# Softmax maxima from row scores, exponentials from transposed scores, projections transposed

**Profile.** One profiled execution on the slowest core, in us unless ns is written; L12 is line 12 of the kernel. 1 busy time (PEld: TensorE's weight loads), 2 busy tenths in 40 slices (PEclk: granted clock), 3 DMA queues, 4 the chain that ended last, 5 costly groups with the idle time before them and its releaser, 6 DMA issues.

```text
span 1917.4 us, 41873 instructions
## 1 busy us (share of the span) xinstructions
PE 1760.3 (92%) x14243; PEld 1487.8 (78%) x14243; DVE 1159.0 (60%) x2424; ACT 845.0 (44%) x2116; POOL 505.7 (26%) x830
## 2 busy tenths in 40 slices
PE   3779999999999987798999999999868999999997
PEld 0458888888888866687888888888746888888885
DVE  1656676676676778475766767677554544454443
ACT  1345555555555565455555555565562110111010
POOL 0442212122122123321221221222221343434342
PEclk8889999999999989899999999999888999999998
DMA  9742403224123141322241231411525111122111
GB/s 331 245 152 68 107 20 93 52 57 109 44 66 86 27 118 45 77 68 53 60 110 44 66 82 29 108 44 33 131 86 181 34 66 64 35 66 66 63 35 44
DMA packets 131627, 156.44 MB, mean 82 GB/s; under 512 B 17522, under 2 KB 83394, under 8 KB 131556
## 3 DMA queue, kind: packets, MB, share of 16 engines
q1 hardware_dynamic: 131556, 155.49, 28.8%
HBM read 88.29 MB, written 16.83 MB: 55 GB/s over the span
## 4 chain that ended last, share of the span: by engine, by line
PE 74%; DVE 10%; issue 5%; ACT 4%; DMA 3%; SPq 2%; POOL 1%; DVEq 0%; ACTq 0%; POOLq 0%
PE ps_t L1035 12%; PE ps_qkv L982 9%; PE ps_s L540 9%; PE ps_qkv L984 8%; PE ps_qkv L983 8%; PE ps_pv L1054 6%; PE ps_s L1023 6%; PE ps_s L501 3%; PE ps_s L503 3%; PE ps_s L502 3%; DVE nmax L1382 2%; DVE probsT L1388 2%; PE ps_pv L1056 1%; PE ps_s L1025 1%; ACT probs L1202 1%
## 5 line engine op out<-in xcount | busy, mean ns | idle before, releaser
L1202 ACT ACTIVATE probs<-ps_s,nmax 128x896 f32<-128x896 f32 (+7 forms) x512 | 380.1, 742 | 301.1 <-DVE nmax L1382 278.6
L1382 DVE TENSOR_REDUCE nmax<-ps_s 128x1 f32<-128x896 f32 (+7 forms) x512 | 384.8, 752 | 80.8 <-PE ps_s L1025 78.3
L982 PE MATMUL ps_qkv<-w_hi,hT_hi 128*128 128x384 f32 x1024 | 390.6, 381 | 10.5 <-DVE w_lo L1358 7.4
L1035 PE MATMUL ps_t<-ident,probs 128*128 128x128 f32 x2304 | 351.3, 278 | 36.2 <-ACT probsT L1209 12.9
L984 PE MATMUL ps_qkv<-w_hi,hT_lo 128*128 128x384 f32 x1024 | 349.4, 341 | 0.0
L983 PE MATMUL ps_qkv<-w_lo,hT_hi 128*128 128x384 f32 x1024 | 348.0, 340 | 0.0
L1518 POOL TENSOR_TENSOR rope_a<-qkv_sb,rope_tab 128x128 f32<-128x128 f32 x256 | 122.9, 500 | 849.4 <-ACT qkv_sb L1184 759.0
L1035 PEld LDWEIGHTS ps_t<-ident,probs 128*128 128x128 f32 x2304 | 276.5, 143 | 60.1 <-issue 17.5
L1388 DVE COPY probsT<-ps_t 128x512 f32<-128x512 f32 (+3 forms) x384 | 238.7, 622 | 128.7 <-PE ps_t L1035 123.8
L1023 PE MATMUL ps_s<-qk_stack 96*128 96x512 f32 (+3 forms) x768 | 263.0, 397 | 24.3 <-DMA qk_stack<-qkT 15.9
L982 PEld LDWEIGHTS ps_qkv<-w_hi,hT_hi 128*128 128x128 f32 x1024 | 201.1, 196 | 21.0 <-issue 15.7
(11 more groups left out here) (173 smaller groups left out, 2687.8 us busy)
## 6 DMA issues: line engine op xcount, KB each, us to landing
qk_stack<-qkT SPq DMA_DIRECT2D x384, 128.0 KB, 2.4
probs<-in_L_wmod_dram SPq DMA_DIRECT2D x5, 2048.0 KB, 8.4
probsT<-in_L_wmod_dram SPq DMA_DIRECT2D x5, 2048.0 KB, 10.8
w_raw<-in_L_attn_wq_dram SPq DMA_DIRECT2D x16, 512.0 KB, 4.3
w_raw<-in_L_attn_wk_dram SPq DMA_DIRECT2D x16, 512.0 KB, 5.6
w_raw<-in_L_attn_wv_dram SPq DMA_DIRECT2D x16, 512.0 KB, 6.6
a_raw<-attn_scratch SPq DMA_DIRECT2D x16, 512.0 KB, 4.8
x<-in_L_attn_x_dram SPq DMA_DIRECT2D x16, 512.0 KB, 3.4
```

What stands on the lines that cost most here:

```text
L982: pe.matmul(ps_qkv[:, 0:3 * P], hh, w_hi[:, kt, :], start=(kt == 0), stop=False)
L1035: mm = pe.transpose(ps_t[r % 2][:, j * P:(j + 1) * P], probs[:, h, (k0 + j) * P:(k0 + j + 1) * P], ident[:, :])
L1202: act.activation(probs[:, h, 0:w], ps_s[n % 2][:, 0:w], ACT.Exp, bias=nmax[:, n:n + 1], scale=1.0, accum_out=sums[:, n:n + 1]).then_inc(ex ...
L1382: dve.tensor_reduce(nmax[:, n:n + 1], ps_s[n % 2][:, 0:w], AX_X, ALU.max, negate=True).then_inc(max_ok, 1)
```

**Starting point.**

| | before |
|---|---|
| profiled execution | 1919.17 us, span 1917.4 us, granted TensorE clock 0.966 of full speed |
| PE (TensorE) busy | 1760.3 us, 92% |
| DVE (VectorE) busy | 1159.0 us, 60% |
| ACT (ScalarE) busy | 845.0 us, 44% |
| POOL (GpSimd) busy | 505.7 us, 26% |
| DMA | 156.44 MB, mean 82 GB/s |

**Task.**

```python
h = layernorm(x) * (1 + ca) + sa
q, k, v = ((h @ w).reshape(b, s, 32, 32) for w in (wq, wk, wv))
q, k = rotary(q), rotary(k)
scores = where(causal, einsum('bqhd,bkhd->bhqk', q, k) / sqrt(32), lowest)
attn = einsum('bhqk,bkhd->bqhd', softmax(scores), v).reshape(b, s, d)
x = x + ga * (attn @ wo)
# then a gated base layer with eight low-rank experts, which the change leaves as it is
```

**Modification.** Attention goes by pairs of heads (32 pairs of 12 key and query tiles). The row scores remain, without the mask, and give the maximum alone: VectorE adds the mask while it reduces. The maxima are turned, rounded, and placed by a DMA as a 97th row under the stacked queries, against a row of -1 under the keys, so that a second product, with the keys on the partitions, comes out less its maximum. ScalarE takes the exponential of that straight into the layout that the product with the values needs; a product with ones gives the sums. The projections come out transposed, 512 tokens wide, and rotary is done on that form; only v is turned. The loops over groups are unrolled.

```diff
-NT = S // P ... HU = GH * NT
+TILES = [(c, kt) for c in range(2) for kt in range(4 * (c + 1))]          # 12 for a pair of heads
+ROWS = [(qt, part, h) for qt in range(NT) for part in range(qt // 4 + 1) for h in range(2)]   # 24
+ROW_SLOTS = {2: 3, 3: 3, 4: 2, 5: 3, 6: 3, 7: 2, 8: 3, 9: 3, 10: 2}
...
 # TensorE
-                    pe.matmul(ps_qkv[:, 0:3 * P], hh, w_hi[:, kt, :], start=(kt == 0), stop=False)
-                    pe.matmul(ps_qkv[:, 0:3 * P], hh, w_lo[:, kt, :], start=False, stop=False)
-                    mm = pe.matmul(ps_qkv[:, 0:3 * P], hl, w_hi[:, kt, :], start=False, stop=(kt == KT - 1))
+                if m0 == 0:
+                    elif 0 < n < 5:
+                        pe.wait_ge(rope_mul, 4 * t + n)
+                for m in range(m0, m1):
+                    mm = pe.matmul(ps_qkv[:, :], w[:, j, kt, :], h[:, kt, cols], start=(m == 0), stop=(m == 3 * KT - 1))
...
-                pe.matmul(ps_s[n % 2][:, w - P:w], ident16[:, :], mask[:, :], start=False, stop=True).then_inc(s_ok, 1)
-                        mm = pe.transpose(ps_t[r % 2][:, j * P:(j + 1) * P], probs[:, h, (k0 + j) * P:(k0 + j + 1) * P],
-                                          ident[:, :])
+            def row(u, k):
+                bank = ring_bank(("row", u, k))        # two banks in turn
+                pe.matmul(bank[:, 0:c1 - c0], stk[0:3 * HD, u % 2, 0, h, qt * P:(qt + 1) * P],
+                          stk[0:3 * HD, u % 2, 1, h, c0:c1], start=True, stop=True).then_inc(row_ok, 1)
+            def scores(u, i):
+                    mm = pe.matmul(ps_s[w % 2][:, h * BANK:h * BANK + n],
+                                   stk[0:3 * HD + 1, u % 2, 1, h, kt * P:(kt + 1) * P],
+                                   stk[0:3 * HD + 1, u % 2, 0, h, q0:q0 + n], start=True, stop=True)
+            def values(u, i):
+                for h in range(2):
+                    pe.matmul(ps_pv[h * HD:(h + 1) * HD, off:BANK], v_all[:, t % 2, kt, at:at + HD],
+                              probsT[:, w % 4, h, 0:n], start=first, stop=last, tile_position=(0, h * HD))
+                for h in range(2):
+                    mm = pe.matmul(ps_pv[(2 + h) * HD:(3 + h) * HD, off:BANK], ones[:, :],
+                                   probsT[:, w % 4, h, 0:n], start=first, stop=last, tile_position=(0, (2 + h) * HD))
...
+                for i in range(NU):
+                    scores(u, i)
+                    for k in rows_of(u, i):
+                        row(u + 1, k)
+                    if chain_part(u, i):
+                        chain(*chain_part(u, i))
+                    values(u, i - 1)
...
 # ScalarE
-                act.activation(probs[:, h, 0:w], ps_s[n % 2][:, 0:w], ACT.Exp, bias=nmax[:, n:n + 1], scale=1.0,
-                               accum_out=sums[:, n:n + 1]).then_inc(exp_ok, 1)
+                act.activation(probsT[:, w % 4, :, 0:n], ps_s[w % 2][:, :].rearrange("p (h n) -> p h n", h=2)[:, :, 0:n],
+                               ACT.Exp, scale=SCALE).then_inc(ex_ok, 1)
...
 # VectorE
-                dve.tensor_reduce(nmax[:, n:n + 1], ps_s[n % 2][:, 0:w], AX_X, ALU.max, negate=True).then_inc(max_ok, 1)
+                    dve.tensor_reduce(smax_part[:, u % 2, h, qt % 4:qt % 4 + 1], bank[:, 0:c1 - c0], AX_X,
+                                      ALU.max).then_inc(max_ok, 1)
+                dve.tensor_tensor_reduce(masked[:, h, 0:c1 - c0], bank[:, 0:c1 - c0], mask[:, BANK - (c1 - c0):BANK], 1.0,
+                                         least, ALU.add, ALU.max,
+                                         smax[:, u % 2, qt // 4, h, qt % 4:qt % 4 + 1]).then_inc(max_ok, 1)
-                dve.tensor_copy(probsT[:, k0:k0 + m, n % GH, :],
-                                bank[:, 0:m * P].rearrange("p (k q) -> p k q", k=m)).then_inc(ev["dve"], 1)
+            def rope_products(t, n):
+                dve.tensor_tensor(rope_a[:, :], ps_qkv[:, :], rope_cos[:, cols], ALU.mult)
+                dve.tensor_tensor(rope_b[0:half, :], ps_qkv[half:P, :], rope_sin[half:P, cols], ALU.mult)
+                dve.tensor_tensor(rope_b[half:P, :], ps_qkv[0:half, :], rope_sin[0:half, cols], ALU.mult).then_inc(rope_mul, 1)
+            def triangle(u, i):
+                dve.tensor_tensor(part, part, mask_t[:, :].unsqueeze(1).broadcast_to([P, 2, P]),
+                                  ALU.add).then_inc(tri_ok, 1)
+            def invert(x, q):
+                dve.reciprocal(rinv[0:half, x % 2, cols], pv_sb[half:P, x % 2, cols]).then_inc(rinv_ok, 1)
```

More of the change, by code:

```diff
@@ L27 @@
 MAX_THRESHOLD = 0.125
+LEAST = -3e38
 MASKED = -1e30
+SCALE = HD ** -0.5
 AGW = ER + 10
 MODC = 6 * D // BANK
[L31 to L52, removed]
@@ L64 @@
+EARLY_ROWS = sum(qt < 4 for qt, _, _ in ROWS)
+ROW_SLOTS = {2: 3, 3: 3, 4: 2, 5: 3, 6: 3, 7: 2, 8: 3, 9: 3, 10: 2}
+FIRST_ROW = {s: sum(n for q, n in ROW_SLOTS.items() if q < s) for s in ROW_SLOTS}
+M0_SLOT = 8
+assert sum(ROW_SLOTS.values()) == NR
 NORM_STEPS = [("stats", 0), ("norm", 1), (("turn", 0), 3), (("scale", 0), 3), (("turn", 1), 4), (("split", 0), 4),
               (("scale", 1), 5), (("split", 1), 6)]
[L68 to L108, removed]
@@ new lines, in chains_of, with chain_part, chain_ended @@
+def chains_of(u):
+    t, p = u // 2, u % 2
+    if u == 2 * G - 1:
+        return t + 1, [0, 1, 2, 3]
+    if t % G == G - 1:
+        return t, []
+    return t + 1, [4, 5] if p else [0, 1, 2, 3]
+def chain_part(u, i):
+    t, cs = chains_of(u)
+    if not cs:
+        return None
+    slots = NU // len(cs)
+    n = KT // slots * slots
+    k, part = i // slots, i % slots
+    cuts = [KT * 3 * q // slots for q in range(slots + 1)]
+    return t, cs[k], cuts[part], cuts[part + 1]
+def chain_ended(u, i):
+    if i == 0:
+        if u % (2 * G) == 0:
+            return None
+        u, i = u - 1, NU
+    got = chain_part(u, i - 1)
+    if got is None or got[3] != 3 * KT or got[1] > 3:
+        return None
+    return got[:2]
@@ new lines, with norm_steps, v_turn @@
+LN_U = 2 * G - 2
+NORM_AT = {}
+for tt_ in range(NT):
+    for what_, at_ in NORM_STEPS:
+        NORM_AT.setdefault(1 + (5 * tt_) // 2 + at_, []).append((tt_, what_))
+SPILL = range(2 * NU, max(NORM_AT) + 1)
+def norm_steps(u, i):
+    if u == LN_U:
+        ks = [2 * i, 2 * i + 1]
+    elif u == LN_U + 1 and i == 0:
+        ks = list(SPILL)
+    else:
+        ks = []
+    return [s for k in ks for s in NORM_AT.get(k, [])]
+def v_turn(u, i):
+    t, p = u // 2, u % 2
+    if p and i == 8 and t % G < G - 1:
+        return t + 1, 0
+    if not p and i == 1 and t % G:
+        return t, 1
+    return None
@@ new lines, in ring_order, with before @@
+def ring_order():
+    ring = [("tab", k) for k in range(4)]
+    def before(b):
+        u0, t0 = b * 2 * G, b * G
+        ring.extend(("row", u0, k) for k in range(EARLY_ROWS))
+        ring.append(("v", t0, 0))
+        ring.extend(("row", u0, k) for k in range(EARLY_ROWS, NR))
+        ring.append(("v", t0, 1))
+        ring.append(("m", u0, 0))
+    for u in range(PAIRS):
+        if u % (2 * G) == 0:
+            before(u // (2 * G))
+        for i in range(NU):
+            if i == 0:
+                ring.append(("m", u, 1))
+            ring.extend(("row", u + 1, k) for k in rows_of(u, i))
+            ring.extend(("ln", tt, what[1]) for tt, what in norm_steps(u, i) if what[0] == "turn")
+            if i == M0_SLOT + 1 and rows_of(u, 2):
+                ring.append(("m", u + 1, 0))
+            if v_turn(u, i):
+                ring.append(("v", *v_turn(u, i)))
+    return ring
@@ L164, in adaln_block @@
         hT_hi = sb("hT_hi", [P, KT, S], F32R)
-        qk_stack = sb("qk_stack", [3 * HD, 2, GH, S], F32R)
+        stk = sb("stk", [P, 2, 2, 2, S], F32R)
         hT_lo = sb("hT_lo", [P, KT, S], F32R)
[L168 to L188, removed]
+        w_raw = sb("w_raw", [P, 3, KT, P], F32)
+        w_hi = sb("w_hi", [P, 3, KT, P], F32R)
+        w_lo = sb("w_lo", [P, 3, KT, P], F32R)
+        rot = sb("rot", [P, 2, 2, S], F32)
+        rope_cos = sb("rope_cos", [P, S], F32)
+        rope_sin = sb("rope_sin", [P, S], F32)
+        rope_a = sb("rope_a", [P, BANK], F32)
+        rope_b = sb("rope_b", [P, BANK], F32)
+        rope_sum = sb("rope_sum", [P, BANK], F32)
+        vT = sb("vT", [P, BANK], F32)
+        v_all = sb("v_all", [P, 2, NT, P], F32)
+        probsT = sb("probsT", [P, 4, 2, BANK], F32)
+        pv_sb = sb("pv_sb", [P, 2, BANK], F32)
+        rinv = sb("rinv", [P, 2, BANK], F32)
+        attn = sb("attn", [P, 2, BANK], F32)
+        mask = sb("mask", [P, BANK], F32)
+        mask_t = sb("mask_t", [P, P], BF16)
+        masked = sb("masked", [P, 2, BANK], BF16)
+        ones = sb("ones", [P, HD], F32)
+        smax = sb("smax", [P, 2, 2, 2, 4], F32)
+        smax_part = sb("smax_part", [P, 2, 2, 4], F32)
+        m_rows = sb("m_rows", [8, 2, P], F32R)
         sel = sb("sel", [P, B], F32)
@@ L274, in adaln_block @@
         ln_lo = sem("ln_lo")
[L275 to L302, removed]
```

(304 more changed lines are left out.)

770 lines of the change are left out of this document (342 added, 428 removed).

**Estimate beforehand.** TensorE was taken as the bound, VectorE as second limit. Groups falling from 81.5 to 72 us gave 150 us less; exposed starts, about 20 us twice, and unrolled code left about 85 less: 1835 us, 1750 to 1930 at eight in ten.

**Effect.** The kernel now needs 40.2% more time.

The kernel became much slower: 2690.08 us (median) against 1913.3 us for the kernel before (ten runs of each), a ratio of 1.4021 with a 95% interval of 1.3972 to 1.407. The profiled execution took 2696.68 us, its span 2694.9 us.

What follows compares the result with a forecast made beforehand.

Steps and rivals of the forecast that it cites:

- VectorE would hold TensorE up at the PSUM banks: Attention: with two banks for rows and one for projections, TensorE waits for VectorE's work bunched in nine slots; no size given.
- its 72 us a group: Attention: forecast time of a group after the change, from 81.5 us before; 150 us less over 16 groups.
- the other 20 are waits: Attention group before: 20 of 81.5 us are waits for VectorE and ScalarE, small transposes and switching between short products.
- 61 us that the chain gave to its terms: TensorE, group before: projections 30, turning probabilities 14.4, row scores 7.2, values 7.2, mask and sums 1.2 each.
- the gain of 9.5 us: Attention: forecast saving of each of 16 groups, 150 us less in all.
- TensorE's own work: Attention: removing 14.4 + 1.2 + 1.2 and some 1.5 us outweighs added products; falls by only about 3 us a group.
- the second score product: TensorE in attention: an added score product of the same columns, forecast at 7.2 us a group.
- For the values: TensorE's product with the values: another 7.2 us a group, since two of four strips now hold ones.
- 47 to 56 us a group: VectorE, the second limit: row maxima 27 us, triangles 7, rotary products 8, reciprocals 5 to 14.
- The way to slower that was named: VectorE's slots exceed TensorE's: group 82 us, kernel near 1965 us; chance of slower by over 1% 0.19.
- The exposed starts of the two sequences: Start of each sequence: first rows and v projections have nothing to hide behind, costing about 20 us, twice.
- the unrolled code: Unrolled loops over groups: forecast to cost "some more" beside the exposed starts, without a figure.

**Why the prediction was wrong.**

The forecast was 1835 us, with a chance of 0.70 on faster; the kernel took 2690 us against 1913 before.

**The main cause is that TensorE waits in attention: 34.8 us of a group's 126.4 us after the change, 1.5 of 77.3 before.** Its queue holds, in one order, the scores of this pair, the row scores of the next, the projections of the next group and the products with the values, and each needs another engine's or a DMA's answer within a few us. In the waits that were tested, that answer stood behind something unrelated in its own queue. With nothing changed but the order in three queues, and no work taken away, the kernel went from 2690.08 to 2299.91 us, which is 390 of the 777 us lost. One wait, for 12 stacking DMAs behind a store, was 206 us of this by itself; rotary products behind a mask and copies behind an exponential, put right together and without it, were 154. The prediction took it that VectorE would hold TensorE up at the PSUM banks, but its 72 us a group had no price for that, and it named no new wait for a DMA or for ScalarE. In a steady group these new waits measured 14.9 us for the stacking, 9.4 at the banks for rows, 5.6 ahead of projections and 3.3 for copies of v. Putting them at nothing is the step that cost most.

**The waits were charged a second time, by the clock.** In the steady groups before, the granted clock was 1.00, the upper of its two levels (2.4 GHz); after, 0.85 on average, with stretches at 0.50 (1.2 GHz) behind the waits. Counted along the records, 25 of the 91.6 us that TensorE was busy in a group lay at the lower level. At the upper one that work would take half as long, so the clock cost 12.5 us. So 126.4 is about 79 us of work at full clock, 12.5 for the clock and 34.8 of waiting. The test was to add work: 116 useless products a group in the waits brought the group's clock to 0.99 and the kernel from 2690.08 to 2597.63 us. The Trainium skill, "TensorE: Matmul & The Clock Gate", section "HAM oscillation — how this bites in real kernels", describes this pattern, a wait between bursts of products after which each burst starts at the low clock; the trace agrees, with projections 0.43 us apart behind the waits and 0.23 elsewhere. The prediction had no term for the clock.

**The step that failed first: "the other 20 are waits".** The prediction took 81.5 us for a group, subtracted 61 us that the chain gave to its terms, and called the rest waits and switching that wider products could win back. The stretch of one steady group says otherwise: 75.8 of 77.3 us busy, at full clock. The 20 us were mostly not there: 81.5 was a mean that held the one long group at the change of sequence (134 us), and the chain's terms left out work, 61 us where TensorE was busy for 75.8. There was about 1.5 us of waiting to win, and of the gain of 9.5 us that was forecast for a group, 6.5 had to come out of the 20 (the other 3 out of TensorE's own work).

**TensorE's own work was forecast to fall by 3 us a group; it rose by 3 to 5**, from 75.9 us to 79.0, and to about 80 in the kernel with the three queues reordered. Two terms were too small, both taken from the chain's shares. Busy time of TensorE in one group, for the values and the row scores before, and in the reordered kernel for the products with the ones (those with the values overlap them, 20.80 too) and for the second score product:

```profile
306.60:383.90 77.30, 9.52 (x288) 7.40 (x288) 1.00 0.27 68
306.60:383.90 77.30, 16.07 (x48) 7.92 (x48) 1.00 0.27 68
...
775.30:870.60 95.30, 20.80 (x98) 3.50 (x96) 0.98 0.29 56
775.30:870.60 95.30, 15.14 (x48) 7.22 (x48) 0.98 0.29 56
```

For the values 7.2 us more were allowed, since two of the four column strips in which they are computed now hold the sums' ones; it became 11 more. For the second score product 7.2 us were allowed; it was busy for 15.1, about as the row scores are. Neighbouring products overlap in such figures: all score products together, the mask's with them, went from 18.4 to 27.6 us, 9.2 more where 6.0 were forecast.

**VectorE was sized rightly and read wrongly.** 47 to 56 us a group were forecast, 55.5 measured, the masked reduction near the plain one's price (of its terms the reciprocals, at 15.2 us, lay above their 5 to 14). But that is 44% of the new group, and before it VectorE had 53.3 us of work in 77.3 while TensorE stood still for 1.5 in all. So its load alone does not explain the waits. What counted was where an instruction stands in the queue: VectorE stood idle for 3.1 us ahead of a mask that waited for scores, for the last 1.3 us of it with the input of the rotary products ready behind the mask, and TensorE then waited 2.6 us for a row maximum behind those products. The Trainium skill, "Perfetto Trace Analysis", section "Tensor Engine Instruction (MATMUL, LD_WEIGHTS)", notes that VectorE and ScalarE are strictly first in, first out; the trace agrees with it here.

**The way to slower that was named was the wrong one.** It needed reciprocals and masked reductions at several times a reduction's price. The reciprocals did cost 0.95 us for 128 columns, where a reduction of 128 columns took 0.29, but half of the 777 us came back with order alone, at unchanged VectorE work (55.5 and 55.7 us a group).

**The exposed starts of the two sequences, where the first rows and the projections of v have nothing to hide behind, were forecast at 20 us each.** The first exponential came at 193.0 in place of 135.6 us, 57 later. The group at the change of sequence took 192 us in place of 134, 57 more too, of which a steady group's growth (77.3 to 126.4) is 49.

**What stays open.** With the three queues reordered the kernel is still 1.2026 times the kernel before. By its trace a group takes about 97 us: 12.7 of waiting, some 4 for the clock and 80 of work. The row maximum is still what TensorE waits for most (74.8 us over the kernel, 107.6 before the reordering). No run removed these waits or the longer start, and whether the form can reach 77 us a group was not tried. Nor was the unrolled code tested by itself.

**What to carry to other kernels.**

Before a gain is booked against idle time, read one steady stretch of the engine that is to gain: its busy time and its granted clock say how much waiting there is, while a chain's shares and a mean over groups do not. When a rewrite has TensorE wait for answers of other engines or DMAs in every step, write down for each wait what stands ahead of the answer in its own queue, SyncE's included, and how long that takes to issue. Price a wait of TensorE above its length: the products behind it may run at the low clock.

**What the runs showed that was not expected.**

Adding 116 useless products a group made the kernel 92 us faster. Behind and between waits of only 1.6 and 2.6 us the granted clock averaged 0.64 over 13 us (953.2 to 966.5 us of the kernel after). Twelve DMAs of 64 KB take 7.7 us to issue from one queue, and a pair of heads needs 24 of them in this form; the kernel before needed 24, of 128 KB, for four heads. And the two repairs of order were worth more together (390 us) than apart (206 and 154): with the queues of VectorE and ScalarE reordered alone, waits for the stacking rose from 211.0 to 248.4 us, so part of that gain was waited out there.
